# Compares of VectorE read PSUM, where TensorE spreads a row of source nodes; fewer second tiles made on TensorE, and 18 pairs of gather slots

## The diff under test

TensorE now multiplies a matrix of ones by a diagonal of the tile's source nodes, which gives the row of nodes on all partitions in `node_ps`, and VectorE's compares read it there; ScalarE makes the diagonal. The broadcast DMA and the cast go. The second made tile is kept in groups 9, 11, ... 21 alone, so that 30 tiles are made and 361 gathered (before 36 and 355). The steps at which compares and made tiles stand move, some steps have two compares, and ScalarE's order changes: the first diagonal of node types is made ahead of the counts, and the copy of `node_ps` and the next group's diagonals follow the zeroing. There are 18 pairs of slots, which move within the same buffer.

```diff
@@ -48,7 +48,7 @@
     ITERS = (PAIRS - LATE) // BODY
     assert PAIRS - LATE - ITERS * BODY == 1 and NB == 4 * ITERS + 1 and R * W <= 512
     AHEAD = 128
-    SLOTS = 12
+    SLOTS = 18
     TURN = 2 * SLOTS
     H_SCALE = 4096.0
     MID = NB * P // 2
@@ -149,8 +149,9 @@
         assert NB * P <= 8 * CB * (R + WQ)
         fetch = union_c[:, 0:NB * P].rearrange("p (b e) -> p b e", e=P)
-        src_row = sb("src_row", [P, 2, P], I32)
-        src_r16 = sb("src_r16", [P, 2, P], F16)
+        src_f = sb("src_f", [P, TC], F32)
+        diag = sb("diag", [P, 2, P], F16)
+        ones16 = sb("ones16", [P, P], F16)
         node_col = sb("node_col", [P, NB], F32)
         node_of = union_d.bitcast(F16)[:, 0:NB * P].rearrange("p (b e) -> p b e", e=P)
@@ -241,8 +242,9 @@
         out_mm = sem("out_mm")
         fin = sem("fin")
         os_free = sem("os_free")
-        row_in = [sem("row_in0"), sem("row_in1")]
-        row_used = sem("row_used")
+        cols_ready = sem("cols_ready")
+        diag_ready = sem("diag_ready")
+        row_mm = sem("row_mm")
         count_set = sem("count_set")
         fetch_oh = sem("fetch_oh")
         fetch_mm = sem("fetch_mm")
@@ -273,28 +275,36 @@
             steps = []
             for g in range(1, NB - 1):
-                steps.append(PPB * g)
-                if 9 <= g <= NB - 4:
-                    steps.append(PPB * g + PPB // 2)
+                steps.append(PPB * g + 2)
+                if g % 2 == 1 and 9 <= g <= NB - 4:
+                    steps.append(PPB * g + 5)
             return steps
         jobs = fetch_jobs()
         PARTS3 = len(FETCH_PARTS)
         def fetch_pair(k):
-            return LATE + jobs[k] + PPB - 1
+            return LATE + jobs[k] + 5
         def group_of(k):
             return jobs[k] // PPB
+        def jobs_of(g):
+            return [k for k in range(len(jobs)) if group_of(k) == g]
+        def second(k):
+            return 1 if k > 0 and group_of(k - 1) == group_of(k) else 0
         fetched_pairs = {fetch_pair(k): k for k in range(len(jobs))}
-        def compare_at(step):
+        def compares_at(step):
+            got = []
             for k, first in enumerate(jobs):
-                ahead = 3 if first % PPB == 0 else 2
+                ahead = 1 + second(k)
                 if first - ahead <= step < first - ahead + PARTS3:
-                    return k, step - first + ahead
-            return None
+                    got.append((k, step - first + ahead))
+            return got
         def made_at(step):
@@ -303,25 +313,42 @@
                     return k, step - first
             return None
-        def sp_load_row(sp, k):
-            sp.wait_ge(row_used, k + 1)
-            tile = 2 * fetch_pair(k) + 1
-            sp.dma_start(src_row[:, k % 2, :],
-                         src[bass.ds(tile * P, P)].rearrange("(o e) -> o e", o=1).to_broadcast([P, P])
-                         ).then_inc(row_in[k % 2], 16)
+        def act_rows(act, g):
+            for k in jobs_of(g):
+                if k == 0:
+                    act.wait_ge(cols_ready, 1)
+                before = [j for j in range(k) if second(j) == second(k)]
+                if before:
+                    act.wait_ge(row_mm, before[-1] + 1)
+                tile = 2 * fetch_pair(k) + 1
+                nc.scalar.activation(diag[:, second(k), :], id16[:, :], ACT.Copy,
+                                     scale=src_f[:, tile:tile + 1]).then_inc(diag_ready, 1)
+        def row_of(k):
+            return node_flat[:, 512 * second(k):512 * second(k) + P]
+        def pe_rows(pe, g):
+            for k in jobs_of(g):
+                pe.wait_ge(diag_ready, k + 1)
+                pe.wait_ge(hn_ready, g + 2)
+                nc.tensor.matmul(row_of(k), ones16[:, :], diag[:, second(k), :], start=True, stop=True).then_inc(row_mm, 1)
+        def pe_rows_used(pe, g):
+            if jobs_of(g):
+                pe.wait_ge(fetch_oh, PARTS3 * (jobs_of(g)[-1] + 1))
         def dve_fetch(dve, k, part):
-            p = k % 2
             if part == 0:
-                dve.wait_ge(row_in[p], (k // 2 + 1) * 16)
-                nc.vector.tensor_scalar(src_r16[:, p, :], src_row[:, p, :], float(-MID), None,
-                                        ALU.add).then_inc(row_used, 1)
-                dve.wait_ge(row_used, k + 3)
+                dve.wait_ge(row_mm, k + 1)
             dve.wait_ge(fetch_mm, PARTS3 * k + part + 1)
             first, end = FETCH_PARTS[part]
             nc.vector.tensor_tensor(fetch[:, first:end, :],
-                                    src_r16[:, p:p + 1, :].to_broadcast([P, end - first, P]),
+                                    row_of(k).unsqueeze(1).to_broadcast([P, end - first, P]),
                                     node_of[:, first:end, :], ALU.is_equal).then_inc(fetch_oh, 1)
         def pe_fetch(pe, k, part):
@@ -568,9 +595,6 @@
             sp.wait_ge(flag_ready, 1)
             bad = sp.value_load(flag[0:1, 0:1], min_val=0, max_val=FLAG_MAX)
             with sp.If(bad < 1):
-                sp_load_row(sp, 0)
-                sp_load_row(sp, 1)
                 sp.wait_ge(c_out, 2 * CITERS + 1)
                 sp.wait_ge(c_out_v, 2 * CITERS + 1)
                 wide = "t n -> (t n)"
@@ -591,9 +615,6 @@
                 sp_load_pieces(sp, 1)
                 for b in range(NB - 1):
-                    for k in range(2, len(jobs)):
-                        if group_of(k) == b + 2:
-                            sp_load_row(sp, k)
                     if b >= 2:
                         sp_store(sp, b - 2, b % 2, b // 2 - 1)
                     if b >= 2 and b % 2 == 0:
@@ -620,6 +641,7 @@
         def _(pool):
             nc.gpsimd.memset(ones[:, :], 1.0)
             nc.gpsimd.memset(ones_b[0:PIECES, :], 1.0)
+            nc.gpsimd.memset(ones16[:, :], 1.0)
             nc.gpsimd.memset(zcol[:, :], 0.0)
             nc.gpsimd.memset(id32[:, :], 0.0).then_inc(consts, 1)
             nc.gpsimd.memset(bias[:, :], 0.0).then_inc(consts, 1)
@@ -746,6 +768,8 @@
             with act.If(bad < 1):
                 act.wait_ge(seg_ready, 1)
                 act.wait_ge(cnt_zeroed, 2)
+                act.wait_ge(mask_ready, 1)
+                act_node(act, 0, 0)
                 for i in range(CITERS):
                     for q in range(2):
                         batch = 2 * i + q
@@ -755,30 +779,30 @@
                             last = nc.scalar.activation(cnt_q[(q + v) % 2][:, bass.ds(at[v], WQ)],
                                                         count_a[q][:, v * WQ:(v + 1) * WQ], ACT.Copy)
                         last.then_inc(c_out, 1)
-                zero_present()
-                act.wait_ge(mask_ready, 1)
-                act_node(act, 0, 0)
                 nc.scalar.activation(node_of, node_col[:, :].unsqueeze(2).to_broadcast([P, NB, P]),
                                      ACT.Copy).then_inc(count_set, 1)
+                act_node_out(act, 0, 0)
                 def body(i, first):
                     for g in range(4):
                         b = 4 * i + g
-                        act_node_out(act, b, g % 2)
                         act_node(act, b + 1, (g + 1) % 2)
+                        if b >= 1:
+                            act_bias(act, b, g % 2)
+                            if jobs_of(b):
+                                act_fetch(act, jobs_of(b)[0])
+                            act_zero_quarters(act, b - 1, (g - 1) % 4)
+                        act_node_out(act, b + 1, (g + 1) % 2)
+                        act_rows(act, b + 1)
                         if b == 0:
+                            zero_present()
                             act.wait_ge(ind_in, 16)
-                        act_bias(act, b, g % 2)
-                        if b >= 1:
-                            made = [k for k in range(len(jobs)) if group_of(k) == b]
-                            act_fetch(act, made[0])
-                            act_zero_quarters(act, b - 1, (g - 1) % 4)
-                            if len(made) == 2:
-                                act_fetch(act, made[1])
+                            act_bias(act, 0, 0)
+                        if len(jobs_of(b)) == 2:
+                            act_fetch(act, jobs_of(b)[1])
                 body(0, True)
                 for i in range(1, ITERS):
                     body(i, False)
-                act_node_out(act, NB - 1, 0)
                 act_bias(act, NB - 1, 0)
             with act.Else():
                 zero_present()
@@ -887,6 +911,8 @@
                         if is_fetched(pair, 1):
                             pe.wait_ge(fetched, fetched_pairs[pair] + 2)
                         sums(pair, u % 4)
+                        if v == 0:
+                            pe_rows(pe, 4 * i + g)
                         made = made_at(pair - LATE)
                         if made is not None:
                             pe_fetch(pe, made[0], made[1])
@@ -897,8 +923,9 @@
```

(15 more changed lines are left out.)

## What the kernel has to compute

```python
h = jnp.maximum(_layernorm(x), 0.0)
hW = jnp.einsum('nd,tdf->tnf', h, W_edge) + b_edge[:, None, :]
msg = hW[etypes, src]
seg = dst * T + etypes
counts = jax.ops.segment_sum(jnp.ones(msg.shape[0]), seg, num_segments=N * T)
msg = msg / counts[seg][:, None]
agg = jax.ops.segment_sum(msg, dst, num_segments=N)
hN = jnp.einsum('nd,tdf->tnf', h, W_node) + b_node[:, None, :]
out = x + relu(hN[ntypes, jnp.arange(N)] + agg)
```

## Where the time went without the edit

| | |
|---|---|
| median of 3 runs | 519.44 us (517.66 to 520.13) |
| the profiled execution, its own time | 522.13 us |
| its span | 520.2 us, mean granted clock 0.996 |
| PE busy | 446.2 us, 86% |
| VectorE (DVE) busy | 380.5 us, 73% |
| GpSimd (POOL) busy | 370.5 us, 71% |
| ScalarE (ACT) busy | 182.8 us, 35% |
| the chain that ended last | PE 69%, POOL 9%, issue 8%, DVE 5%, DMA 4% |

### Profiler output for the unedited kernel

How to read it: one execution, slowest core, us unless ns; L and a number is a source line. 1 busy time by engine, 2 the same in 40 slices (tenths; PEclk the granted TensorE clock), 3 DMA queues, 4 the chain that set the end, 5 groups by cost and what they waited for, 6 DMA issues and landing times.

```text
span 520.2 us, 10711 instructions
## 1 busy us (share of the span) xinstructions
PE 446.2 (86%) x3541; PEld 348.3 (67%) x3541; DVE 380.5 (73%) x1041; ACT 182.8 (35%) x415; POOL 370.5 (71%) x376
## 2 busy tenths in 40 slices
PE   0329975799999987879999999999999998999797
PEld 0228863577777755657767867876877786787475
DVE  5986636697788876677876986786888778777742
ACT  2772145353433442134143143323414324323400
POOL 5357776777777777777777777777777777777730
PEclk9999999899999999999999999999999999999999
DMA  6281243422222222222222222222222222222210
GB/s 177 76 209 49 53 72 99 99 64 61 63 59 62 61 55 61 56 61 56 67 60 60 62 68 58 62 67 57 63 69 62 55 64 62 59 67 58 56 37 12
DMA packets 31101, 35.37 MB, mean 68 GB/s; under 512 B 7151, under 2 KB 24795, under 8 KB 30987
## 3 DMA queue, kind: packets, MB, share of 16 engines
q0 software_dynamic: 11360, 23.29, 17.3%
q1 hardware_dynamic: 18387, 10.63, 8.0%
q10 hardware_dynamic: 1296, 0.71, 0.6%
HBM read 30.44 MB, written 4.16 MB: 67 GB/s over the span
## 4 chain that ended last, share of the span: by engine, by line
PE 69%; POOL 9%; issue 8%; DVE 5%; DMA 4%; ACT 2%; SPq 1%; DVEq 0%; ACTq 0%; POOLq 0%
PE acc L861 17%; PE misc L332 16%; PE out_ps L424 13%; POOL G L543 9%; PE out_ps L406 7%; PE acc L475 5%; PE node_ps L394 3%; PE node_ps L844 3%; PE misc L844 2%; DMA xs<-in_x_dram 2%; PE out_ps L408 2%; DMA G<-h_table,src_t 1%; PE out_ps L844 1%; DVE S L1148 1%; SPq L555 1%
## 5 line engine op out<-in xcount | busy, mean ns | idle before, releaser
L543 POOL DMA_INDIRECT G<-h_table,src_t x355 | 358.8, 1011 | 118.5 <-issue 95.7
L1148 DVE TENSOR_TENSOR S<-S,acc 128x352 f32 x196 | 101.1, 516 | 73.3 <-PE acc L861 72.4
L861 PE MATMUL acc<-oh,G 128*128 128x192 f16 (+1 forms) x782 | 127.1, 287 | 28.8 <-issue 21.7
L861 PEld LDWEIGHTS acc<-oh,G 128*128 128x128 f16 x782 | 67.8, 99 | 85.1 <-issue 53.3
L332 PE MATMUL misc<-hh,union_c 128*128 128x256 f16 x900 | 115.9, 273 | 0.0
L1137 DVE TENSOR_SCALAR oh<-iota,seg 128x352 f16<-128x352 f16 (+1 forms) x395 | 101.5, 306 | 4.7 <-issue 4.7
L424 PE MATMUL out_ps<-w_all,union_a 128*128 128x128 f32 (+1 forms) x768 | 93.9, 276 | 0.0
L332 PEld LDWEIGHTS misc<-hh,union_c 128*128 128x128 f16 x900 | 86.3, 98 | 7.8
L424 PEld LDWEIGHTS out_ps<-w_all,union_a 128*128 128x128 f32 (+1 forms) x768 | 89.3, 189 | 0.4
L502 DVE TENSOR_TENSOR union_a<-S,acc 128x512 f32<-128x512 f32 (+1 forms) x100 | 67.0, 675 | 27.1 <-PE acc L475 11.0
L323 DVE TENSOR_TENSOR union_c<-src_r,union_d 128x1024 f16<-128x1024 f16 (+1 forms) x108 | 76.7, 710 | 1.2
(11 more groups left out here) (112 smaller groups left out, 230.0 us busy)
## 6 DMA issues: line engine op xcount, KB each, us to landing
G<-h_table,src_t POOLq DMA_INDIRECT x355, 2.6
src_row<-in_src_dram SPq DMA_DIRECT2D x36, 64.0 KB, 2.9
h_table<-hh SPq DMA_DIRECT2D x5, 320.0 KB, 3.0
out_dram<-os SPq DMA_DIRECT2D x24, 64.0 KB
xs<-in_x_dram SPq DMA_DIRECT2D x4, 320.0 KB, 5.5
w_all<-in_L_gnn_W_node_dram SPq DMA_DIRECT2D x1, 512.0 KB
union_a<-cnt_table SPq DMA_DIRECT2D x2, 200.0 KB, 2.8
piece_table<-rc_p SPq DMA_DIRECT2D x1, 300.0 KB, 3.0
```

Of the source, the lines that this page charges most:

```text
L543: nc.gpsimd.indirect_dma_start(out=G[:, slot, :], out_offset=None, in_=h_table[:, :], in_offset=bass.IndirectOffsetOnAxis(ap=index, axis=0 ...
L861: last = nc.tensor.matmul(window[:, :, 0:w], G[:, 2 * g_slot + a, part * D:(part + 1) * D], oh[:, o, a, 0:R * w].rearrange("p (t n) -> p t ...
L1148: nc.vector.tensor_tensor(span, span, window[:, :, 0:w], ALU.add).then_inc(s_add, 1)
```

## Timing with the edit

Change in run time: +13.6%.

| | before | after |
|---|---|---|
| median | 519.68 us (10 runs, 517.66 to 523.42) | 591.57 us (9 runs, 587.16 to 592.46) |
| profiled execution, its own time | 522.13 us | 592.39 us |
| span | 520.2 us | 590.6 us |
| mean granted clock | 0.996 | 0.835 |

The changed kernel takes 1.136 times as long, with a 95% interval of 1.132 to 1.140: about 72 us slower, where 7 us faster was forecast.

The account below looks back on a forecast made before the run. It took TensorE to set the pace before and GpSimd after; +7.5 us of gathers, about -12 us of GpSimd's wait and 2 to 3 us less backlog summed to about -7 us: 512.5 us, range 506.5 to 521.

Parts of the forecast that it names:

- TensorE sets the pace: Groups with two made tiles, kernel before: TensorE busy 48.17 of 50 us between 300 and 350 us.
- GpSimd is close behind: Same stretch: a gather costs GpSimd about 1.25 us together, and it gives 39 in 50 us, 1.28 us each.
- Six made tiles fewer: Made tiles on TensorE: six of 36 left out at 3.2 us each, 19 us less; GpSimd then sets the pace.
- The 3 us allowed for the 30 matmuls that spread the rows: TensorE: the 30 new row matmuls give back some 3 us of the 19 us saved.
- Deeper slots and less work on TensorE: Ring of slots: 18 instead of 12 and lighter TensorE take about 12 us off GpSimd's 14.7 us wait.
- the backlog: TensorE's work left behind the last gather: 2 to 3 us less, as TensorE is nearer to the gathers.
- the six gathers: GpSimd's added gathers in place of made tiles: 6 x 1.25 = +7.5 us.
- A compare of 1024 elements from PSUM: VectorE: about 1.2 us where SBUF took 0.71; some 1.3 us more for each made tile, net of the cast.
- A group of two such tiles: VectorE's work rises from 14.4 to 17.0 us in a group of 14 gathers, 17.9 us; just fits.
- the step with two compares: In groups of two made tiles, a step with two compares will hold TensorE for a moment; no size given.
- The way to the other side: Longer compares between one-hots and adds: TensorE waits about 1 us each made tile, time near 525 us; chance of slower 0.14.

## Afterwards

### Why the prediction was wrong

The main cause of the measured outcome, 591.57 us where it was 519.68: the change moved the three compares of a group's first made tile onto steps 1 to 3 of the group (a step is the work on one pair of tiles, eight to a group), where VectorE already has the quarters of a block to scale. There VectorE needs 2.9 us a step where it needed 1.6, and TensorE, which has about 2 us of work in a step at full clock, waits for it. Each group of one made tile grew from 14.96 us to about 20 us while GpSimd was ahead. With one made tile in each group, compares at steps 4 to 6 gave 519.96 us and compares at steps 1 to 3 gave 576.54 us, with the same compares from PSUM in both; the made tile's matmuls and ScalarE's copy moved with them. Two things made it worse. The compares last 1.26 us in place of 0.71; read from a copy in SBUF at the same steps, they gave 572.43 us, 19 us less than 591.57. And TensorE's idle time lowered its granted clock from 1.00 to 0.50 once in each of the groups 3 to 23; with the gaps filled by matmuls that nobody reads the clock was 0.994 and the kernel took 563.09 us, 28 us less. These gains overlap and are not to be added up.

Point by point:

- *TensorE sets the pace where two tiles a group are made, and GpSimd is close behind.* For the kernel before, its trace bears this out (TensorE busy 48.2 of the 50 us from 300 us on), and GpSimd was closer behind than thought: with six made tiles fewer and 18 pairs of slots alone it took 519.47 us, hardly less.
- *Six made tiles fewer take 19 us off TensorE, and GpSimd then sets the pace.* In the changed kernel it does not: GpSimd waits 60.4 us for TensorE, and 14.7 us before. TensorE's busy time rose by 43 us. The 3 us allowed for the 30 matmuls that spread the rows come from no line of the profile before; in the changed kernel these matmuls kept TensorE busy 6.9 us.
- *Deeper slots and less work on TensorE take about 12 us off GpSimd's wait, and 2 to 3 us off the backlog.* Mis-sized even alone: with these two parts of the change the wait fell by 6.8 us, to 7.9, the six gathers cost about 7.5 us by 1.25 us each, and the 8 us between the last gather and the last sums stayed. The whole was worth 2 us (ratio 0.9966, 0.9934 to 0.9999) and not 7.
- *A compare of 1024 elements from PSUM takes about 1.2 us, some 1.3 us more for each made tile.* The duration was right: 1.216 us for 1024 elements, 1.347 for 1152, where SBUF took 0.685 and 0.760. The Trainium skill, "VectorE: DVE Perf Modes", section "Why PSUM operands drop a tier", holds that a PSUM operand of 32 bits brings an operation down to one element a cycle. The trace agrees: 1.02 ns for each further element (131 ns for 128), where SBUF with float16 had 0.59 ns.
- *A group of two such tiles has 17.0 us of VectorE's work in 17.9 us, which just fits.* This is the step that failed. The sum itself came out: in the group of two made tiles from 253 to 275 us VectorE was busy 17.06 us. But the group lasted 22 us and not 17.9. A sum over the group was set against the group's length, where the order inside the group decides. VectorE's work lies in steps 1 to 3, where it needs about 9 us; TensorE's heavy work lies in steps 3 to 7, where VectorE waits for it. The banks let one run only a step or two ahead of the other, so that both waits are paid. Before, the first tile's compares stood at steps 5, 6 and 7 of the group ahead, beside TensorE's multiplications by the weights; those of the second stood at steps 2 to 4, at 0.7 us each. The diff shows that they moved. The prediction named only the step with two compares, yet groups 2 to 8, with one made tile before and after, lost 4 us each, and leaving out all second tiles gave back 15 of the 72 us.
- *The way to the other side: the longer compares stand between one-hots and adds, TensorE waits about 1 us for each made tile, near 525 us.* The wait was real and not far from that size: 41.4 us for 30 made tiles, 1.4 us each. But the kernel took 591.57 us and not about 525, for this way left out that VectorE sets the pace of whole steps where the compares meet the quarters, and the clock.
- *The clock* was nowhere in the sum, since the kernel before shows 0.996. In the changed kernel TensorE was busy 1.27 us of the 4 us from 320 to 324 us and the clock was 0.50 for about 7 us after. The Trainium skill, "TensorE: Matmul & The Clock Gate", section "HAM oscillation — how this bites in real kernels", describes a kernel that pays this lowered clock once in each turn of its loop, for gaps in which the engine waits. The trace agrees: each of the groups 3 to 23 has its dip, and the run with the gaps filled has none behind the first 100 us.

What stays open: the kernel of 519.96 us moved the compares, the made tile's matmuls and ScalarE's copy together. A lead of two steps in place of one changed nothing (577.21 us against 576.54), so a matmul just behind its compare is not the cause: TensorE then waited 46.1 us for VectorE's adds in place of 41.6 us for its compares. The place of the matmuls at steps 5 to 7 and of ScalarE's copy was not tried by itself. Nor was a kernel of 30 tiles with all compares off the quarters' steps. In the kernel of 519.96 us GpSimd, with 368 gathers, sets the pace, so it does not show how fast the later places alone would be.

### What to carry to other kernels

Where two engines can be only a step or two apart, compare their work step by step, not over the whole loop: here 17 us of VectorE's work, set against 17.9 us, came with a group of 22 us. When a diff moves an operation in the order, its new neighbours are a cost of their own, to be read from the timeline. A gap on a TensorE that was always busy can cost more than its length: here 1.27 us of work in 4 us was followed by about 7 us at half the clock.

### What the runs showed of the hardware

Matmuls that nobody reads made a kernel 28 us faster: 25 a group, 75 us of TensorE's busy time in all, raised the granted clock from 0.86 to 1.00 in the stretch from 300 to 400 us. In the phase of the counts, on the other hand, the lower clock costs nothing. Its small matmuls of 44 columns go at the same rate at either level. One stretch of it in the kernel before:

```profile
50.00:55.00 5.00, 5.00 (x57) 4.26 (x55) 2.97 (x11) 0.64 (x7) 4.09 (x4) 1.00 0.24 57
```

The same stretch in the changed kernel:

```profile
50.00:55.00 5.00, 5.00 (x57) 4.27 (x54) 3.43 (x11) 1.17 (x10) 3.78 (x5) 0.50 0.17 44
```

TensorE issues 57 matmuls in these 5 us at a clock of 1.00 and 57 at 0.50. A mean clock by itself says nothing of time lost; the stretch in which it is low does. Two executions of the changed kernel with mean clocks of 0.835 and 0.881 took 592.39 and 592.44 us, and two of the kernel before with 0.931 and 0.996 took 520.17 and 520.34 us.
